# Order of the transfer jobs in one step of a pipelined two-layer transformer block, and the slot of VectorE's reciprocal

**Profiler page.** How to read it: one execution, slowest core, us unless ns; L and a number is a source line. 1 busy time by engine, 2 the same in 40 slices (tenths; PEclk the granted TensorE clock), 3 DMA queues, 4 the chain that set the end, 5 groups by cost and what they waited for, 6 DMA issues and landing times.

```text
span 1008.8 us, 31066 instructions
## 1 busy us (share of the span) xinstructions
PE 968.4 (96%) x9716; PEld 648.4 (64%) x9716; DVE 825.3 (82%) x1841; ACT 847.7 (84%) x1859; POOL 711.0 (70%) x979
## 2 busy tenths in 40 slices
PE   5889999999999999999999999999999999999896
PEld 4656666666666666666666666666666666666554
DVE  6867888888888888878888888887888888888765
ACT  5479999999999999888888888888888888888673
POOL 3967999999999999987556556655655665565243
PEclk7989999999999999999999999999999999999998
DMA  5754555655565555565565565555455655655411
GB/s 157 194 149 125 155 156 150 168 158 139 151 172 148 149 161 152 128 177 147 147 169 148 147 158 163 156 151 159 141 153 166 162 157 143 165 163 142 118 48 42
DMA packets 144854, 149.74 MB, mean 148 GB/s; under 512 B 26346, under 2 KB 126954, under 8 KB 135578
## 3 DMA queue, kind: packets, MB, share of 16 engines
q1 hardware_dynamic: 144770, 148.68, 54.0%
HBM read 112.00 MB, written 34.60 MB: 145 GB/s over the span
## 4 chain that ended last, share of the span: by engine, by line
PE 56%; DMA 18%; SPq 16%; issue 3%; DVE 2%; POOL 2%; ACT 2%; POOLq 0%; DVEq 0%; ACTq 0%
PE ps_st L816 16%; PE ps_pv L846 16%; PE ps_mx L833 13%; DMA rs<-o_sb 9%; SPq L368 5%; DMA scale_dram<-rinv 5%; SPq L387 3%; SPq L400 3%; PE ps_small L917 2%; DMA qs<-mrow 2%; PE ps_small L883 2%; SPq L382 2%; PE ps_small L886 2%; PE ps_small L903 2%; PE ps_small L909 2%
## 5 line engine op out<-in xcount | busy, mean ns | idle before, releaser
L693 DVE TENSOR_REDUCE mx<-ps_mx 128x2 f32<-128x512 f32 x1024 | 667.3, 683 | 127.5 <-PE ps_mx L833 120.7
L565 ACT ACTIVATE pt<-ps_st 128x512 f32<-128x512 f32 x1024 | 582.9, 596 | 120.9 <-PE ps_st L816 115.2
L816 PE MATMUL ps_st<-qs,ks 102*128 102x256 bf16 x2048 | 394.2, 275 | 13.2 <-DMA qs<-mrow 10.5
L833 PE MATMUL ps_mx<-ks,qs 100*128 100x256 bf16 x2048 | 395.1, 274 | 8.1 <-DVE mx L693 4.1
L846 PE MATMUL ps_pv<-pt,vpad 128*32 128x256 f32 x4096 | 274.4, 385 | 0.5 <-ACT pt L565 0.5
L816 PEld LDWEIGHTS ps_st<-qs,ks 102*128 102x128 bf16 x2048 | 172.3, 97 | 156.3 <-issue 92.6
L833 PEld LDWEIGHTS ps_mx<-ks,qs 100*128 100x128 bf16 x2048 | 188.5, 98 | 57.4 <-DVE mx L693 21.2
L490 POOL TENSOR_TENSOR x1b<-x,pack_rows 128x256 f32<-128x256 f32 x64 | 46.6, 729 | 182.3 <-DVE x L728 149.7
L846 PEld LDWEIGHTS ps_pv<-pt,vpad 128*32 128x32 f32 x4096 | 106.9, 109 | 99.0 <-issue 38.1
L464 POOL TENSOR_TENSOR ctxw<-o_sb,rb 128x512 f32<-128x512 f32 x62 | 79.0, 1274 | 11.5 <-DMA rb<-scale_dram 11.4
L440 POOL TENSOR_TENSOR part<-rest,part 128x512 bf16<-128x512 f32 x62 | 71.8, 1158 | 4.9
(11 more groups left out here) (98 smaller groups left out, 1062.1 us busy)
## 6 DMA issues: line engine op xcount, KB each, us to landing
qs<-q_dram SPq DMA_DIRECT2D x63, 576.0 KB
ks<-k_dram SPq DMA_DIRECT2D x189, 192.0 KB
rb<-scale_dram SPq DMA_DIRECT2D x124, 128.0 KB
q_dram<-part SPq DMA_DIRECT2D x64, 192.0 KB
k_dram<-part SPq DMA_DIRECT2D x192, 64.0 KB
xa<-in_x SPq DMA_DIRECT2D x16, 256.0 KB, 3.0
xr<-in_x SPq DMA_DIRECT2D x16, 256.0 KB, 3.8
mid<-x SPq DMA_DIRECT2D x16, 256.0 KB, 5.4
```

The costliest lines, as they stand in the source:

```text
L565: nc.scalar.activation(pt[:, u, h % 4], ps_st[:, ST_BANK[h]], ACT.Exp, scale=float(D) ** -0.5).then_inc(exp_ok, 1)
L693: nc.vector.tensor_reduce(mx[:, n.ring(2, 2), :, h], ps_mx[:, h % 2], AX, ALU.max, negate=True).then_inc(mx_ok, 1)
L816: last = mm(ps_st[:, ST_BANK[h], s], ks[0:KALL, r, h, s * 128:s * 128 + 128], qs[0:KALL, r, h, :], start=True, stop=True)
L833: last = mm(ps_mx[:, h % 2, i], qs[0:KMAX, r, h, i * 128:i * 128 + 128], ks[0:KMAX, r, h, :], start=True, stop=True)
```

**Starting point.**

| what | before |
|---|---|
| time, median of 3 runs | 1005.26 us (1002.96 to 1007.76) |
| the profiled execution: its time, its span | 1010.54 us, 1008.8 us |
| busy: TensorE, ScalarE, VectorE, GpSimd | 96%, 84%, 82%, 70% |
| share of the 16 DMA engines, mean rate | 54.0%, 148 GB/s |
| chain that ended last | PE 56%, DMA 18%, SPq 16% |
| two links of it | DMA rs<-o_sb 9%, DMA scale_dram<-rinv 5% |
| SyncE's queue waits for scale_dram<-rinv | 76.9 us in 62 waits |
| the four issues of sums, in one step | 2.35 to 2.39 us |
| bytes of one step: stacks, parts, rb | 1152 KB, 384 KB, 256 KB |

**Task.**

```python
x = L0_attn_a_x                                  # (32, 256, 128)
x = x + _L0_attn_a_ref(_layernorm(x, axis=-1), L0_attn_a_Wq, ...)   # rope(q), rope(k), softmax(q k / sqrt(8)) v, Wo
x = x + _L0_ffn_ref(_layernorm(x, axis=-1), L0_ffn_W, ...)          # x (W + up_aux up down down_aux)^T + b
x = x + _L0_attn_b_ref(_layernorm(x, axis=-1), L0_attn_b_w_q, ...)  # scaled ternary weights
x = x + _L0_ffn_ref(_layernorm(x, axis=-1), L0_ffn_W, ...)
return x
```

**Change tried.** The jobs of SyncE's queue in a step change places: sums go ahead of stacks, and rows ahead of parts. The reciprocal of VectorE, which reads what sums brings, moves from behind the maximum of slot 12 to behind that of slot 9. What each job transfers and waits for stays.

```diff
 DVE_AT = {"st2_0": 2, "aggr2": 3, "st1_0": 6, "st1_1": 6, "aggr1": 7, "x2_0": 10, "x2_1": 10,
-          "recip": 12, "x1": 14}
+          "recip": 9, "x1": 14}
...
-SP_ORDER = ["stacks", "sums", "parts", "rows", "reciprocals"]
+SP_ORDER = ["sums", "stacks", "rows", "parts", "reciprocals"]
```

**Estimate beforehand.** TensorE's matmuls and a 14.72 us ring through SyncE's queue, nearly equal, were taken to bound a step; 27.9 / 3 + 10.5 gives 20 us at best, 5 us counted: 1000 us, 8 in 10 between 980 and 1027.

**After the run.** The kernel now needs 15.6% more time.

The changed kernel took 1165.41 us (median of four runs, 1156.46 to 1180.82) against 1004.11 us before: a ratio of 1.156, with a 95% interval of 1.152 to 1.161. The ratio leaves out the run of 1180.82 us, which was over 1.5% above the fastest and had the lowest mean clock (0.928). The kernel is slower by 16%, and lies far outside the predicted range.

The account below looks back on a forecast made before the run.

Parts of the forecast that it names:

- the predicted range: Whole kernel: between 980 and 1027 us, with 8 chances in 10.
- VectorE's wait for them, 27.9 us: VectorE's wait for the sums: 27.9 us would go, of which TensorE feels perhaps a third.
- the other side: Stacks leave behind sums; landing half a microsecond late in 62 steps gives about 1026 us; slower by over 0.5%: 0.34.
- the margin of the stacks: From stacks leaving to the scores that read them: 8.7 us left where there were 12.8.
- The queue's own ring: SyncE's queue, issues plus landing of the reciprocals: 14.6 us against 14.72 before, losing again most of what is won.
- The landing: Reciprocals behind stacks, x and parts, some 1.8 MB: perhaps 3.3 us after their issue in place of 1.72.
- the issues: SyncE's issues of sums, stacks, rows, parts, reciprocals and rb: about 11.3 us.
- The gain that was counted: Waits saved on TensorE: 20 us at best, of which a quarter to a third, 5 us, was counted.
- the two gains: A third of VectorE's 27.9 us wait for sums, and up to 10.5 us from the maxima's row ahead of parts.

**Why the prediction was wrong.**

**What it had right.** It said that the sums would land in time for slot 9 and that VectorE's wait for them, 27.9 us, would go: 4.0 us are left, in one wait. It also named the way in which the time could end on the other side: stacks that leave only behind the sums, and scores of slot 0 that wait for them. That way is what happened. The prediction gave it a price of half a microsecond a step and made it the lesser case.

**The main cause.** The change puts the loads of the stacks, 1152 KB that TensorE needs for its scores, behind the queue's wait for the output copy and behind the four issues of the sums. The output copy comes from slot 3 of a step, the stacks are needed in slot 0 of the next, and slot 0 leads to the next output copy: the late load closes a ring over the whole step. In the changed kernel's chain it lasts 16.25 us: 6.85 us of landing, 3.8 us of slots 0 to 3, 3.1 us of copy and sums, 2.5 us of issuing stacks; with a store of x among them it lasts 16.9 us. Before the change a step lasted 14.8 us. With sums ahead of stacks as the only change the kernel took 1283 us (one run); with rows ahead of parts as the only change, 1015 us. With rows ahead of parts and the stacks held until the output copy, but the sums issued behind them, it took 1042 us: the wait alone costs little, and it takes the wait and what is issued between it and the stacks together.

**The step that failed first: the margin of the stacks.** The prediction had the stacks leave near 506.6 us and the scores start at 515.28 us, a margin of 8.7 us, and its strongest case for a slower kernel let them come half a microsecond too late in each step. No landing time was set against the margin. The changed trace has it: from the first issue of the stacks at 311.13 us until slot 0 starts at 320.46 us, with the row behind them landed, pass 9.3 us. The margin was too large as well. It was read in a step of 15.4 us, where the mean step lasted 14.8; in that one slot 0 starts 3.8 us ahead of the next output copy, 11.0 us behind the last, and the stacks leave 3.1 to 3.8 us behind the last, so that 7.2 to 7.9 us are left. The stacks and the row come 1.4 to 2.1 us too late in each step in place of 0.5, and 14.8 us become 16.25 to 16.9. Going through this loop as a ring, as the prediction did for the queue, gives the same; it was done for one ring and not for the other.

**The name of the wait.** TensorE's 118 us of waits bear the name of the row, 16 KB, and the row had moved forward. It was late because it was queued behind 1152 KB of stacks. With the row issued ahead of them, its waits were gone and TensorE waited 166 us for the stacks, at 1243 us (one run). The Trainium skill says, in "DMA: Bandwidth & Descriptors", section "Queues, rings and completion order", that on each DMA engine the descriptors of one queue are consumed in ring order; the trace agrees, as the small transfer landed 6.7 us behind its issue with the stacks ahead of it.

**The queue's own ring.** The prediction saw a second ring through SyncE's queue alone, from its issues over the landing of the reciprocals back to its issues, and put it at 14.6 us, with 11.3 us of issues and 3.3 us for the reciprocals to land. In the changed kernel the step from 324.90 us shows 15.5 us of it without a store of x, and the one from 308.01 us shows 16.0 us with one. The landing was well judged (the queue waited 3.1 and 3.3 us for it); the issues were not, with 12.4 and 12.8 us, as the two for the reciprocals took 2.0 us in place of 1.2 and the store was left out. At full clock this ring was only about 0.6 us a step shorter than the one over the stacks. By these figures, which come from steps that the other ring had lengthened, it alone would have kept the kernel from gaining anything. GpSimd's 149 us of waits for the spread reciprocals show no cost: with 63 us of them taken away, by issuing the reciprocals ahead of parts, the kernel took 1176 us (one run).

**The clock.** The prediction had no term for it. TensorE stood still for 1.2 to 3.3 us in each step, and in 22 of 60 its granted clock fell from 1.00 to 0.50, the lower of its two levels. In these, slots 0 to 3 lasted 5.1 to 6.5 us in place of 3.8, in all 43 us more on the ring, and the steps took 17.5 to 20.5 us. Seven small matmuls put into the standstill kept the clock up (mean 0.991 against 0.947), and the kernel with this added work took 1112 us, a ratio of 1.113 in place of 1.156. That is the same 43 us, on the base of 1000 us; the remaining 113 us are the rings. The Trainium skill describes the pattern in "TensorE: Matmul & The Clock Gate", section "HAM oscillation — how this bites in real kernels": a wait for a transfer in each round of a loop lets the clock fall, and the next round starts slow, in that case in every round. The trace agrees in part, with 0.50 from 214 to 220 us behind a standstill from 211.9 to 214.1 us; in the other 38 steps the clock stayed at 1.00 though TensorE stood still there too.

**The gain that was counted.** The prediction let the row ahead of parts give back up to 10.5 us, TensorE's wait for it. With this swap alone that wait did fall to 2.0 us, but VectorE's wait for the sums rose from 27.9 to 50.2 us and the kernel was 1.1% slower. The sum took the two gains as independent of each other, though the one changed the wait on which the other rests.

**What stays open.** The move of the reciprocal to slot 9 was not run by itself, and every kernel here with sums ahead of stacks but one has it. In the kernel with sums ahead of stacks and the reciprocal in slot 12, the queue waited for it only 6.7 us in 3 waits, so little can hang on it there. How much of the two rings would be left without the other was not measured. The kernel that held the stacks until the output copy had the reciprocal in slot 12, and its stacks did not wait for the store of x, so the share of the four issues of sums, 2.3 us, is not shown apart from these.

**What to carry to other kernels.**

Moving a job ahead in an in-order queue also moves its waits ahead of all that follows: list for each follower its deadline, and add up the ring from the event now waited for, over issue and landing, back to that event. A large transfer that must be there at the start of a step should not stand behind a result of that same step. When a wait carries the name of a small transfer, look at what is queued ahead of it, and when an engine begins to wait in every round, ask what its clock will do.

**What the runs showed of the hardware that was not expected.**

- Added work made a kernel faster: with seven small float32 matmuls more in each step, 1.7 us by the trace, the time went from 1165 to 1112 us, and the mean granted clock from 0.947 to 0.991.
- The length of a standstill did not tell whether the clock would fall. Behind one of 1.74 us it fell to 0.50 from about 234.1 us on, when TensorE was at work again; behind one of 3.25 us it stayed at 1.00. The end of each standstill, its length in brackets, and a stretch behind each with its clock in the third column from the right:

```profile
233.36 0.39 PE L816 MATMUL ps_st<-qs,ks 102*128 102x256 bf16 x2 [1.74 <-DMA qs<-mrow]
...
771.72 0.39 PE L816 MATMUL ps_st<-qs,ks 102*128 102x256 bf16 x2 [3.25 <-DMA qs<-mrow]
```

```profile
234.00:237.40 3.40, 3.40 (x24) 2.02 (x26) 2.47 (x5) 2.21 (x5) 3.24 (x6) 0.52 0.13 31
...
771.00:775.00 4.00, 3.28 (x36) 2.26 (x37) 2.38 (x5) 2.13 (x5) 2.45 (x3) 1.00 0.32 86
```

- A transfer of 16 KB took 6.7 to 6.9 us from issue to landing behind 1152 KB in the same queue. The reciprocals' transfers to DRAM, 8 KB each, took 1.72 us before the change, where a load of x of 256 KB was the last ahead of them.
